# Attribute products of the next half chunk issued ahead of the gather of this one, in the edge-gated rounds of a graph network kernel

## Chip, cores, metric

The kernel runs on 1 core of one Trainium2 chip. The metric is the device time of one execution in microseconds (us), lower is better.

## What is computed

Four blocks of a graph network follow one another on 3125 nodes with 64 features and 53125 edges: a relational layer with a GRU, a signed graph convolution, a spline convolution, and a gated layer of five rounds. Only the last block is touched by the change. With `_leaky` as leaky ReLU of slope 0.1, `l` the round, `W1[l]` 64x128, `We1[l]` 32x64 and `We2[l]` 64x64, it is

```python
for l in range(5):
    h = _leaky(x @ W1[l] + b1[l]) @ W2[l] + b2[l]
    e = _leaky(edge_attr @ We1[l] + be1[l]) @ We2[l] + be2[l]
    msg = h[src] * e * dot_scale[l]
    agg = segment_sum(msg, dst, num_segments=n)
    out = x + agg * res_w[l]
    x = layernorm(out) * ln_g[l] + ln_b[l]
```

## The kernel before

Each round has two parts. `edge_gated_nodes` works on the nodes: it ends the round before (sums, layer norm) and computes the table `h` of this one, kept as three bf16 parts per row (`parts`). Then `edge_gated_pass` goes over the edges: they lie in 25 chunks (`CH`) of 25 tiles of 128 edges, and each chunk is done in two halves, k=0 with 13 tiles and k=1 with 12 (`EDGE_HALVES`). With these inputs there is one pass per round, so five passes, 125 chunks and 250 half chunks in the execution.

A half chunk goes through these steps. Names in brackets are functions of the pass:

- TensorE (`hidden`, L1791 and L1793): the edge attributes times `We1`, two banks of hidden values. It increments `hid_sum`.
- ScalarE (`bias`, L1772 and L1774): adds `be1` and moves the two banks to `hid_e` (shown as `parts` in the profile, as they share memory), then increments `hid_biased`.
- VectorE (`leak`, L1851): leaky ReLU in place, increments `hid_ready`.
- TensorE (`gates`, L1804): hidden values times `We2`, one fp32 product per tile (two instructions each in the profile), increments `gate_done`.
- TensorE (`gather`, L1812, its products in the helper at L720): the rows `h[src]` by products of one-hot matrices with the three table parts, 39 or 36 products, increments `gathered`.
- VectorE (`step`): adds `be2` to the gates (two instructions, L1873), multiplies them by the gathered rows (two instructions, L1880), which gives `msg`.
- VectorE: builds the one-hot matrix of the sources for the next chunk (`next_hot`, L703), then `leak` of the next half, then the one-hot matrix of the targets (`build_dst`, L710).
- TensorE (`scatter`, L1826): target one-hot times messages, into one bank per chunk. VectorE adds that bank to the node sums once a chunk (`add_sums`, L739).

Each engine works through its own list in the order in which it is written; semaphores tie the lists. The order on TensorE is written out in its `turn`: for half k, `gates` of k, `gather` of k, `hidden` of the next half, `scatter` of the half before. `hidden` waits for `hid_biased` of this half (its two banks have been read) and, for k=0 of a chunk, for `attr_loaded`. `gather` waits for `hot_ready` and for `msg_ready` of the half before. The order on VectorE, in `step`, is two adds, two multiplies, `next_hot`, `leak` of the next half, `build_dst`, and in k=1 `add_sums`. `sweep` runs the first chunk, then a loop of 11 turns with two chunks each, then the last two chunks. Transfers are issued by SyncE (`refill`), which waits for `hot_ready`, `hid_sum` and `dst_ready` of the chunk that last used the buffer.

The lines on which the prediction rests most are VectorE's waits:

```python
v.wait_ge(gate_done, times(c, U, k + 1))
...
v.wait_ge(gate_biased, times(c, U, k + 1))
v.wait_ge(gathered, times(c, U, k + 1))
```

Of the kernel before, what the change touches and what calls it, by code (L numbers as in the profile page):

```python
# [40 lines left out]
def gnn_kernel(nc, a, out):  # L41
    ctx = ExitStack()
    with ctx:
# [670 lines left out]
        def gather_tiles(masks, width, s, b0, b1, where):  # L714

            table = parts_of(masks * width)
            for b in range(b0, b1):
                for r in range(masks):
                    for k in range(PARTS):
                        m = nc.tensor.matmul(where(b - b0), hot_of(masks, s, r, b1 - b0)[0:TP, (b - b0) * SL:(b - b0 + 1) * SL],  # L720
                                             table[:, b, k, r * width:(r + 1) * width],
                                             start=(r == 0 and k == 0), stop=(r == masks - 1 and k == PARTS - 1))
            return m
# [20 lines left out]
        def times(c, per, plus=0):  # L744

            i, c0 = c
            return c0 * per + plus if i is None else i * (2 * per) + (c0 * per + plus)

        def later(c, d):
            return (c[0], c[1] + d)  # L750
# [5 lines left out]
        def sweep(eng, turn):  # L756

            turn((None, 0), 0)
            with eng.Fori(0, (CH - 3) // 2) as i:
                turn((i, 1), 1)  # L760
                turn((i, 2), 0)
            turn((None, CH - 2), 1)
            turn((None, CH - 1), 0)

        def is_first(c, k=0):
            return c[0] is None and c[1] == 0 and k == 0

        def past_end(c):
            return c[0] is None and c[1] >= CH

        def load_turns(c):

            return c[0] * 16 + 16 * (c[1] // 2 + 1) if c[0] is not None else 16 * (c[1] // 2 + 1)
# [950 lines left out]
        def edge_gated_pass(lev):  # L1724
# [4 lines left out]
            def groups(k):  # L1729

                return 4 - k

            def hid_at(k, g, odd_pair):
                return k + g if not odd_pair else 4 + g

            with nc.Block(no_gpsimd_drain=True) as block:
                @block.sync
                def _(sp):
                    def load_attr_t(c, q):
                        sp.dma_start(attr_t[:, q, :], attr_chunks[bass.ds(lev * CH + c, 1)].rearrange(  # L1740
                            "a p k -> (a p) k")).then_inc(attr_loaded[q], 16)

                    def refill(c, q):
                        before = later(c, -1)
                        sp.wait_ge(hot_ready, times(before, U))
                        load_codes(sp, src_rows, lev, chunk_no(c), q)
                        sp.wait_ge(hid_sum, times(before, U))
                        load_attr_t(chunk_no(c), q)
                        sp.wait_ge(dst_ready, times(before, U))
                        load_pay(sp, lev, chunk_no(c), q)  # L1750

                    for q in range(2):
                        load_attr_t(q, q)
                        load_codes(sp, src_rows, lev, q, q)
                        load_pay(sp, lev, q, q)
                    with sp.Fori(0, (CH - 3) // 2) as i:
                        refill((i, 2), 0)
                        refill((i, 3), 1)
                    refill((None, CH - 1), 0)
                    for q in range(2):  # L1760
                        sp.wait_ge(codes_loaded[q], 16 * (CH // 2 + 1 - q))
                        sp.wait_ge(pay_loaded[q], 16 * (CH // 2 + 1 - q))
                        sp.wait_ge(attr_loaded[q], 16 * (CH // 2 + 1 - q))
# [18 lines left out]
                @block.tensor  # L1782
                def _(pe):
                    def hidden(c, k):
                        n, g0, q = groups(k), 4 * k, c[1] % 2
                        if k == 0:
                            pe.wait_ge(attr_loaded[q], load_turns(c))
                        if not is_first(c, k):
                            pe.wait_ge(hid_biased, times(c, U, k))
                        pe.sem_inc(pe_seen, 1)  # L1790
                        nc.tensor.matmul(ps[:, HA, 0:n * SL], eg[0:D, C_WE1:C_WE1 + 2 * D],  # L1791
                                         attr_t[0:D, q, g0 * SL:(g0 + n) * SL], start=True, stop=True)
                        nc.tensor.matmul(ps[:, HB, 0:3 * SL], eg[D:2 * D, C_WE1:C_WE1 + 2 * D],  # L1793
                                         attr_t[D:2 * D, q, g0 * SL:(g0 + 3) * SL], start=True,
                                         stop=True).then_inc(hid_sum, 1)

                    def gates(c, k):
                        pe.wait_ge(hid_ready, times(c, U, k + 1))
                        if not is_first(c, k):
                            pe.wait_ge(gate_biased, times(c, U, k))  # L1800
                        pe.sem_inc(pe_seen, 1)
                        for t in range(units[k][1] - units[k][0]):
                            r = D * (t % 2)
                            m = nc.tensor.matmul(ps[:, EA + t % 2, (t // 2) * D:(t // 2 + 1) * D],  # L1804
                                                 hid_e[r:r + D, k, hid_at(k, t // 4, (t % 4) // 2), :],
                                                 eg[r:r + D, C_WE2:C_WE2 + D], start=True, stop=True)
                        m.then_inc(gate_done, 1)

                    def gather(c, k):
                        pe.wait_ge(hot_ready, times(c, U, k + 1))  # L1810
                        if not is_first(c, k):
                            pe.wait_ge(msg_ready, times(c, U, k))  # L1812
                        gather_tiles(1, D, k, *units[k],
                                     lambda t: ps[:, GA + t % 2, (t // 2) * D:(t // 2 + 1) * D]).then_inc(gathered, 1)

                    def scatter(c, k):

                        q = c[1] % 2
                        pe.wait_ge(dst_ready, times(c, U, k + 1))
                        pe.wait_ge(msg_ready, times(c, U, k + 1))  # L1820
                        if k == 0 and not is_first(c):
                            pe.wait_ge(acc_added, times(c, 1))
                        b0, b1 = units[k]
                        for t in range(b1 - b0):
                            r = D * (t % 2)
                            m = nc.tensor.matmul(ps[r:r + D, SA + q, 0:WIN],  # L1826
                                                 msg[:, k, (t % 2) * 7 * D + (t // 2) * D:(t % 2) * 7 * D + (t // 2 + 1) * D],
                                                 dsthot[:, k, t, :], start=(k == 0 and t < 2),
                                                 stop=(k == 1 and t >= b1 - b0 - 2))
                        m.then_inc(summed, 1)  # L1830

                    def turn(c, q):
                        for k in range(U):
                            gates(c, k)
                            gather(c, k)
                            ahead, k1 = later(c, (k + 1) // U), (k + 1) % U
                            if not past_end(ahead):
                                hidden(ahead, k1)
                            if not is_first(c, k):
                                scatter(later(c, k - 1), 1 - k)  # L1840

                    hidden((None, 0), 0)
                    sweep(pe, turn)
                    scatter((None, CH - 1), 1)

# [104 lines left out]
```

## Time and profile before

| what | value |
|---|---|
| time, median of 3 runs | 4337.75 us (4333.22 to 4341.92) |
| the profiled execution's own time | 4341.31 us |
| its span in the profile | 4339.3 us |
| mean granted TensorE clock over the span | 0.882 of full speed |
| TensorE busy | 3598.1 us (83%) |
| VectorE busy | 3360.4 us (77%) |
| ScalarE busy | 520.3 us (12%) |
| GpSimd busy | 761.6 us (18%) |
| the five edge passes | from 2440 us on, 322 to 323 us each |

The span starts at 0; the edge-gated rounds take what comes after about 2390 us. A time in the middle of the table is the sum over all instructions of an engine, so it tells how much work there is, not who waits. In the rows below, "x24" is the number of instructions that a row merges, the number ahead of it is their time from the first start to the last end, and what stands in brackets is the idle time of the engine ahead of it and who ended it. An idle time without a bracket is too short to be listed.

### The profile page before, as it was taken

The page shows a single profiled execution, that of the slowest core. Times are in us where ns is not written, and L with a number is a line of the kernel's source. Part 1 is how long each engine was busy: PE and PEld are TensorE (multiplying, and loading weights), DVE is VectorE, ACT ScalarE, POOL GpSimd, SP SyncE. Part 2 cuts the span into 40 slices and gives each one's busy share as a digit, 9 for nine tenths or more (in the row PEclk, how much of TensorE's full clock was granted, in tenths as well). Part 3 has the DMA queues.
Part 4 walks back from the last instruction along what each step waited for, and adds up shares of the span by engine and source line. Part 5 has one row for each costly group of instructions (what it writes and reads, how often), then busy time and mean ns, then how long its engine had stood idle before and what let it go on. Part 6 is the DMA issues. An engine that isn't in the chain of part 4 may idle for free. (4 is left out here: it accounts for less than half of the span.)

```text
span 4339.3 us, 126068 instructions
## 1 busy us (share of the span) xinstructions
PE 3598.1 (83%) x53730; PEld 3118.2 (72%) x53730; DVE 3360.4 (77%) x5122; ACT 520.3 (12%) x976; POOL 761.6 (18%) x476
## 2 busy tenths in 40 slices
PE   6759996996898996987885688788878887887886
PEld 4748986996898996776774477667757766775775
DVE  5648863994898896995991688778868877886987
ACT  1010002001101001001001211211121121112111
POOL 0838701830660750000000000000000000000000
PEclk9879995996899997997995699789969988996998
DMA  1223311330331431221226233033213313331331
GB/s 51 107 29 98 90 50 33 111 94 2 101 103 34 116 97 39 95 98 42 92 75 208 81 102 112 30 121 104 89 65 102 111 42 108 105 101 53 113 104 55
DMA packets 144094, 364.57 MB, mean 84 GB/s; under 512 B 40341, under 2 KB 76241, under 8 KB 143821
## 3 DMA queue, kind: packets, MB, share of 16 engines
q1 hardware_dynamic: 118264, 324.08, 22.9%
q10 hardware_dynamic: 12082, 31.04, 1.9%
q0 software_dynamic: 13600, 7.29, 1.4%
q8 instruction: 115, 1.88, 0.2%
q14 instruction: 33, 0.27, 0.0%
HBM read 327.45 MB, written 34.43 MB: 83 GB/s over the span
## 5 line engine op out<-in xcount | busy, mean ns | idle before, releaser
L720 PE MATMUL ps<-parts,hot 125*128 125x64 bf16 (+1 forms) x28125 | 1170.6, 202 | 86.2 <-DVE hot L703 86.2
L720 PEld LDWEIGHTS ps<-parts,hot 125*128 125x128 bf16 x28125 | 1078.9, 99 | 165.8 <-DVE hot L703 90.2
L710 DVE TENSOR_TENSOR dsthot<-iota,pay 128x952 f32<-128x952 f32 (+1 forms) x750 | 1090.8, 1454 | 21.0 <-PE ps L734 9.7
L734 PE MATMUL ps<-dsthot,msg 128*64 128x136 f32 (+1 forms) x7500 | 698.6, 284 | 48.8 <-DVE msg L859 48.7
L779 POOL DMA_INDIRECT attr_slots<-attr_in,addr x425 | 589.7, 1387 | 404.0 <-DMA attr_in<-in_edge_attr 275.8
L734 PEld LDWEIGHTS ps<-dsthot,msg 128*64 128x64 f32 (+1 forms) x7500 | 598.7, 154 | 82.0 <-issue 70.4
L1804 PE MATMUL ps<-acc,parts 64*128 64x64 f32 x6250 | 424.9, 280 | 211.7 <-DVE parts L1851 211.7
L1804 PEld LDWEIGHTS ps<-acc,parts 64*128 64x128 f32 x6250 | 397.2, 192 | 278.9 <-issue 278.9
L703 DVE TENSOR_SCALAR hot<-codes,code_p 128x768 bf16<-128x768 f16 (+3 forms) x950 | 521.1, 567 | 92.3 <-DMA codes<-src_rows 82.1
L1826 PEld LDWEIGHTS ps<-dsthot,msg 128*64 128x64 f32 x6250 | 367.8, 137 | 165.8 <-issue 158.4
L1826 PE MATMUL ps<-dsthot,msg 128*64 128x136 f32 x6250 | 431.4, 283 | 5.9 <-DVE dsthot L710 5.9
L1851 DVE SCALAR_TENSOR_TENSOR parts<-parts 128x896 f32<-128x896 f32 x250 | 256.3, 1025 | 112.1 <-ACT parts L1774 108.6
L1772 ACT ACTIVATE parts<-ps,acc 128x512 f32<-128x512 f32 x250 | 158.8, 635 | 1353.2 <-PE ps L1793 1353.2
L1873 DVE TENSOR_TENSOR msg<-ps,acc 128x448 f32<-128x448 f32 x500 | 263.6, 569 | 51.5 <-PE ps L1804 48.1
L1791 PE MATMUL ps<-hot,acc 64*128 64x512 f32 x500 | 266.5, 614 | 43.1 <-DMA hot<-attr_slots 43.1
L1711 POOL MEMSET acc<- 128x3261 f32 x5 | 14.1, 2817 | 1625.3 <-PE ps L1590 1533.6
L1880 DVE TENSOR_TENSOR msg<-ps,msg 128x448 f32<-128x448 f32 x500 | 263.9, 569 | 37.1 <-PE ps L720 11.9
L1793 PE MATMUL ps<-hot,acc 64*128 64x384 f32 x500 | 238.8, 559 | 0.0
L848 DVE TENSOR_TENSOR msg<-ps,pay 128x896 f32<-128x896 f32 x200 | 198.2, 991 | 8.6 <-PE ps L720 1.9
L844 DVE TENSOR_TENSOR msg<-ps,pay 128x832 f32<-128x832 f32 x100 | 99.0, 990 | 63.5 <-PE ps L720 60.6
L631 PE MATMUL ps<-acc,hot 125*128 125x100 f32 x850 | 112.8, 297 | 36.6 <-issue 22.4
L1774 ACT ACTIVATE parts<-ps,acc 128x384 f32<-128x384 f32 x250 | 143.2, 573 | 0.0
(270 smaller groups left out, 2776.3 us busy)
## 6 DMA issues: line engine op xcount, KB each, us to landing
codes<-src_rows SPq DMA_DIRECT2D x225, 800.0 KB
hot<-attr_slots SPq DMA_DIRECT2D x125, 448.0 KB
codes<-rel_rows SPq DMA_DIRECT2D x50, 800.0 KB
pay<-pay_dram SPq DMA_DIRECT2D x275, 75.0 KB
attr_slots<-y ACTq DMA_DIRECT2D x1, 11200.0 KB
codes<-attr_slots SPq DMA_DIRECT2D x25, 448.0 KB
attr_slots<-dsthot ACTq DMA_DIRECT2D x25, 448.0 KB
attr_slots<-attr_in,addr POOLq DMA_INDIRECT x425
```

What stands on the lines that cost most here:

```text
L703: m = nc.vector.tensor_scalar(hot_of(masks, s, r, b1 - b0), codes[:, q, b0 * SL:b1 * SL], code_p[:, r:r + 1], None, ALU.is_equal)
L710: return nc.vector.tensor_tensor(dsthot[:, s, 0:n, :], iota[:].unsqueeze(1).to_broadcast([128, n, WIN]), pay[:, q, 0, b0:b1].unsqueeze(2). ...
L720: m = nc.tensor.matmul(where(b - b0), hot_of(masks, s, r, b1 - b0)[0:TP, (b - b0) * SL:(b - b0 + 1) * SL], table[:, b, k, r * width:(r + 1 ...
L734: m = nc.tensor.matmul(o, lhs(b - b0), dsthot[:, s, b - b0, :], start=begin, stop=end)
L779: nc.gpsimd.indirect_dma_start(out=attr_slots[:, :], out_offset=bass.IndirectOffsetOnAxis(ap=addr[:, c, t:t + 1], axis=0), in_=attr_in[:, ...
L1791: nc.tensor.matmul(ps[:, HA, 0:n * SL], eg[0:D, C_WE1:C_WE1 + 2 * D], attr_t[0:D, q, g0 * SL:(g0 + n) * SL], start=True, stop=True)
L1793: nc.tensor.matmul(ps[:, HB, 0:3 * SL], eg[D:2 * D, C_WE1:C_WE1 + 2 * D], attr_t[D:2 * D, q, g0 * SL:(g0 + 3) * SL], start=True, stop=True ...
L1804: m = nc.tensor.matmul(ps[:, EA + t % 2, (t // 2) * D:(t // 2 + 1) * D], hid_e[r:r + D, k, hid_at(k, t // 4, (t % 4) // 2), :], eg[r:r + D ...
L1826: m = nc.tensor.matmul(ps[r:r + D, SA + q, 0:WIN], msg[:, k, (t % 2) * 7 * D + (t // 2) * D:(t % 2) * 7 * D + (t // 2 + 1) * D], dsthot[:, ...
L1851: nc.vector.scalar_tensor_tensor(t, t, 0.1, t, ALU.mult, ALU.max).then_inc(hid_ready, 1)
L1873: m = nc.vector.tensor_tensor(ms[j], rows(EA, j), eg[:, C_BE2:C_BE2 + D].unsqueeze(1).to_broadcast([128, ns[j], D]), op=ALU.add)
L1880: m = nc.vector.tensor_tensor(ms[j], rows(GA, j), ms[j], op=ALU.mult)
```

## The change

In `turn` of TensorE the call of `hidden` for the next half now stands ahead of the call of `gather`:

```diff
                     def turn(c, q):
                         for k in range(U):
                             gates(c, k)
-                            gather(c, k)
                             ahead, k1 = later(c, (k + 1) // U), (k + 1) % U
                             if not past_end(ahead):
                                 hidden(ahead, k1)
+                            gather(c, k)
                             if not is_first(c, k):
                                 scatter(later(c, k - 1), 1 - k)
```

On TensorE, in the body of the loop over chunks, two halves stood like this before. L1804 are the gates, L720 the gather, L1791 and L1793 the attribute products, L1826 the scatter:

```order
L1804 MATMUL ps<-acc,parts 128x64 x13
L720 MATMUL ps<-parts,hot 128x64 x39
L1791 MATMUL ps<-hot,acc 128x384
L1793 MATMUL ps<-hot,acc 128x384
L1826 MATMUL ps<-dsthot,msg 64x136 x12
L1798 REGISTER_ALU
L1804 MATMUL ps<-acc,parts 128x64 x12
L720 MATMUL ps<-parts,hot 128x64 x36
L1787 ISA
L1791 MATMUL ps<-hot,acc 128x512
L1793 MATMUL ps<-hot,acc 128x384
```

The same place on TensorE now:

```order
L1804 MATMUL ps<-acc,parts 128x64 x13
L1791 MATMUL ps<-hot,acc 128x384
L1793 MATMUL ps<-hot,acc 128x384
L720 MATMUL ps<-parts,hot 128x64 x39
L1826 MATMUL ps<-dsthot,msg 64x136 x12
L1798 REGISTER_ALU
L1804 MATMUL ps<-acc,parts 128x64 x12
L1787 ISA
L1791 MATMUL ps<-hot,acc 128x512
L1793 MATMUL ps<-hot,acc 128x384
L720 MATMUL ps<-parts,hot 128x64 x36
```

The two attribute products have moved from behind the 39 (36) gather products to ahead of them; gates and scatter stand where they stood. The order on VectorE, ScalarE, GpSimd and SyncE is the same in both kernels, and so is the number of instructions. The last half of a pass has no next one, so 49 of its 50 gathers get products ahead of them.

## Rows read from the trace of the kernel before

**Rows 1.** Waits over the whole span: engine, line, releaser, total us, times, longest.

```profile
DVE parts L1851 <- ACT parts L1774: 108.6, 192, 1.6
DVE msg L1880 <- PE ps L720: 11.9, 12, 1.2
```

**Rows 2.** Timeline, pass 2, from one `leak` to the next: start, us, instruction, idle.

```profile
2909.56 1.09 DVE L1851 SCALAR_TENSOR_TENSOR parts<-parts 128x896 f32<-128x896 f32 x1 [0.64 <-ACT parts L1774]
2910.57 1.85 DVE L710 TENSOR_TENSOR dsthot<-iota,pay 128x1632 f32<-128x1632 f32 x1
2910.80 1.74 PE L1804 MATMUL ps<-acc,parts 64*128 64x64 f32 x26 [0.72 <-DVE parts L1851]
...
2912.47 1.31 PE L720 MATMUL ps<-parts,hot 125*128 125x64 bf16 x39
...
2912.66 1.09 DVE L1873 TENSOR_TENSOR msg<-ps,acc 128x448 f32<-128x448 f32 x2
...
2913.71 0.59 PE L1791 MATMUL ps<-hot,acc 64*128 64x384 f32 x1
...
2913.89 1.09 DVE L1880 TENSOR_TENSOR msg<-ps,msg 128x448 f32<-128x448 f32 x2
...
2914.56 1.61 PE L1826 MATMUL ps<-dsthot,msg 128*64 128x136 f32 x24
2914.68 0.58 ACT L1772 ACTIVATE parts<-ps,acc 128x384 f32<-128x384 f32 x1 [5.15 <-PE ps L1793]
...
2914.90 0.64 DVE L703 TENSOR_SCALAR hot<-codes,code_p 128x1664 bf16<-128x1664 f16 x1
2915.16 0.57 ACT L1774 ACTIVATE parts<-ps,acc 128x384 f32<-128x384 f32 x1
2915.76 0.96 DVE L1851 SCALAR_TENSOR_TENSOR parts<-parts 128x768 f32<-128x768 f32 x1 [0.22 <-ACT parts L1774]
```

**Rows 3.** Timeline, the half after that, up to its `leak`.

```profile
2916.87 1.56 PE L1804 MATMUL ps<-acc,parts 64*128 64x64 f32 x24 [0.70 <-DVE parts L1851]
...
2918.36 1.22 PE L720 MATMUL ps<-parts,hot 125*128 125x64 bf16 x36
...
2919.51 0.69 PE L1791 MATMUL ps<-hot,acc 64*128 64x512 f32 x1
...
2919.69 1.02 DVE L1880 TENSOR_TENSOR msg<-ps,msg 128x384 f32<-128x384 f32 x2
...
2920.56 1.83 PE L1826 MATMUL ps<-dsthot,msg 128*64 128x136 f32 x26
2920.63 0.61 DVE L703 TENSOR_SCALAR hot<-codes,code_p 128x1536 bf16<-128x1536 f16 x1
...
2921.96 1.09 DVE L1851 SCALAR_TENSOR_TENSOR parts<-parts 128x896 f32<-128x896 f32 x1 [0.72 <-ACT parts L1774]
```

**Rows 4.** Timeline, the next two halves of the loop: gates behind its jump, then two `leak`.

```profile
2923.29 1.74 PE L1804 MATMUL ps<-acc,parts 64*128 64x64 f32 x26 [0.90 <-DVE parts L1851]
...
2928.34 0.96 DVE L1851 SCALAR_TENSOR_TENSOR parts<-parts 128x768 f32<-128x768 f32 x1
...
2934.45 1.09 DVE L1851 SCALAR_TENSOR_TENSOR parts<-parts 128x896 f32<-128x896 f32 x1 [0.64 <-ACT parts L1774]
```

**Rows 5.** Timeline, a half in pass 2 whose gather is slower.

```profile
2971.80 1.09 DVE L1851 SCALAR_TENSOR_TENSOR parts<-parts 128x896 f32<-128x896 f32 x1 [0.72 <-ACT parts L1774]
...
2973.18 1.74 PE L1804 MATMUL ps<-acc,parts 64*128 64x64 f32 x26 [0.94 <-DVE parts L1851]
...
2974.85 1.79 PE L720 MATMUL ps<-parts,hot 125*128 125x64 bf16 x39
...
2979.44 0.96 DVE L1851 SCALAR_TENSOR_TENSOR parts<-parts 128x768 f32<-128x768 f32 x1 [1.04 <-ACT parts L1774]
```

**Rows 6.** Timeline of TensorE, second half of pass 5.

```profile
3994.65 1.60 PE L1804 MATMUL ps<-acc,parts 64*128 64x64 f32 x24 [2.24 <-DVE parts L1851]
3996.18 2.10 PE L720 MATMUL ps<-parts,hot 125*128 125x64 bf16 x36
```

## The prediction

> **What bounds the kernel now.** I first read the busy shares: TensorE is busy for 83% of the span and VectorE for 77% (the table), so neither is full by itself, and the question is which chain goes round in the passes. So I took the waits [rows 1] and then the timeline of one cycle. The reader should look at who is waited for. `leak` (L1851) waits for ScalarE 192 times, 108.6 us in all. The multiplies (L1880) wait for the gather only 12 times, 11.9 us.
>
> The timeline shows a loop over three engines [rows 2, 3]. A `leak` releases the gates 1.24 us after its start (2910.80 − 2909.56). Behind the gates TensorE does the gather, then the attribute products; ScalarE starts when they are through (2914.68) and the next `leak` starts as ScalarE ends (2915.76). VectorE's own work lies beside this: adds at 2912.66, multiplies at 2913.89, one-hot at 2914.90. It is ready for `leak` 0.22 us too early in that half and 0.72 us too early in the next one. So two paths lead from the gates to the next `leak`, almost equally long: gather, attribute products, ScalarE; and adds, multiplies, one-hot. The first wins by 0.2 to 0.7 us. The multiplies need the gather, and it ends (2912.47 + 1.31 = 2913.78) just ahead of their start at 2913.89, so the second path has no slack toward the gather.
>
> **What the change does to these paths.** It adds and removes nothing; it puts the attribute products on the second path and takes the gather off the first. The first path falls far below the second. What is late next is the gather, and behind its wait stand on VectorE the multiplies, the one-hot, the `leak` and with it all gates. I lay both halves out from one `leak` start, at the durations of the rows.
>
> Half with 13 tiles: gates start at 1.24, and the next product on TensorE starts 1.67 later (2912.47 − 2910.80), at 2.91. The attribute products hold TensorE for 0.85 (2914.56 − 2913.71), so the gather starts at 3.76 and ends at 5.07. From the last product to VectorE I take 0.12, as between the gates' end at 2912.54 and the adds at 2912.66: multiplies at 5.19. One-hot 1.01 later (2914.90 − 2913.89), at 6.20, and it takes 0.64: `leak` at 6.84. Before, it was 6.20 (2915.76 − 2909.56): **+0.64 us**. Behind the loop's jump the gates start at 1.33 (2923.29 − 2921.96), so `leak` comes at 6.93 against 6.38 before (2928.34 − 2921.96) [rows 3, 4]: **+0.55 us**.
>
> Half with 12 tiles [rows 3]: gates at 1.11 (2916.87 − 2915.76), next product at 2.60, attribute products 1.05 (2920.56 − 2919.51), gather from 3.65 to 4.87, multiplies at 4.99, one-hot at 5.93, `leak` at 6.54. Before it was 6.20 (2921.96 − 2915.76) and 6.11 (2934.45 − 2928.34) [rows 4]: **+0.34 and +0.43 us**.
>
> A pass has 25 intervals of the first kind and 24 of the second: 25 × 0.595 + 24 × 0.385 = 24.1 us, five passes 121 us. Instructions on VectorE don't follow one another without any gap; 0.02 us at each interval's extra joint adds 5. So **+126 us**. Other work covered: the adds end long before the gather does in both halves, `build_dst` (1.85 us from 2910.57) ends at about 2.9 after the `leak`, ahead of the adds, as now. The scatter is not pushed into the path: it starts at 5.00 and needs 1.61, while the next gates start at 6.84 + 1.11 = 7.95. ScalarE works 1.3 us earlier, into free banks. SyncE gets `hid_sum` earlier and issues the attribute load earlier; no transfer gets later by more than the cycle does. I cost these at nothing. What would bare them: the scatter has 1.34 us to spare, and each us by which it took longer than that would delay the gates by as much.
>
> At the start of a pass, where the 12 waits of the multiplies lie [rows 1], TensorE runs at its low clock; products and gather both take longer there, in the old path as in the new one. I keep the same price.
>
> **The clock** is a cost that no row of this order shows. The idle time ahead of the gates, now 0.70 to 0.94 us, grows: with scatter ends at 6.61 and 6.63 and the next gates at 7.95 and 7.78 it is 1.34 and 1.15. After an idle time of 0.94 the granted clock fell from the upper to the lower level once in pass 2 [rows 5] and in the same manner once in pass 3, out of some 55 halves behind the jump of the loop. After 2.24 us of idle at the upper level (gates 1.60 us) the gather came at the lower one, 2.10 instead of 1.22 [rows 6], the only such case. A fall costs 7.64 (2979.44 − 2971.80) instead of 6.38, 1.26 us; attribute products and gather both lie in the new path, so I keep that. Lower end: no more falls than now, 0. Upper end: every one of the 245 halves, +309 us. I take one half in ten, above the 4% of the nearest row, since both new idle times lie beyond it: (24 − 2) × 1.26 = **+28 us**.
>
> Here a page speaks as well. The Trainium skill, "TensorE: Matmul & The Clock Gate", section "A second HAM failure mode: psum-queue depth-cycling", says that an engine which idles shortly and often between groups of products can swing between the two clock levels and lose throughput so. This trace agrees only in a small way, with two falls in 250 halves; by the page's rule the swings would be the normal case, and the time that of the rival below.
>
> **Sum.** 126 + 28 = 154. The profiled execution took 4341.3 us, 3.6 above the median of the runs, so 4495.3, and against the median **4492 us**, 3.6% slower.
>
> **Rivals.**
>
> - *The clock falls often.* The idle times of 1.15 to 1.34 us lie about a quarter of the way from 0.94 (4%) to 2.24 us (always). By that a quarter of the halves falls, 64 of them: 126 + 62 × 1.26 = 204, **4542 us**. [...]
> - *Faster: the attribute products cost the gather nothing.* If they ran inside the gates' own gaps, the multiplies would not wait, and only the waits for ScalarE would go: up to 108.6 us [rows 1], **4229 us**. The point that decides is how much the gather is delayed: beyond 0.22 us in the first half and 0.71 us in the second VectorE's path grows longer than the old one. The rows give 0.85 and 1.05 us, and the gates already have a product each 0.07 us (1.74/26) without a gap. This is unlikely.
> - *Half of each.* With a delay of some 0.4 us the gain of the second half pays for the first: **4340 us**, no change. That would also be the outcome if the order of products had no effect on when the semaphore of the gather comes.
> - *A smaller loss.* The products behind the gates start sooner than those behind the gather do, or a part of the gather overlaps them; 0.2 us off each half gives 245 × 0.2 = 49 less, and with no falls **4415 us**.
>
> **How the numbers follow.** Forecast (4440 to 4525) 0.66, clock falls often (4525 and above) 0.20, smaller loss 0.07, no change 0.03, faster 0.04. The range leaves out the faster cases, no change, the lowest of the smaller losses and the far end of the clock: 4435 to 4585. Differences within 0.2% are about what a measurement of this kernel can't tell from no change. Faster 0.04, same 0.03, slower 0.93.
>
> **What would show it.** In the profile after: the waits of `leak` for ScalarE are gone or nearly so; L1880 waits for L720 in about all of the 245 halves, 0.9 to 1.1 us each, some 240 us in all; the idle time ahead of the gates is near 1.15 and 1.34 us; two chunks take about 26.9 us instead of 24.9; the durations of L1873, L1880, L703 and L710 are unchanged. Wrong would be: L1880 without waits, a scatter or a transfer that ends a wait instead of the gather, or a granted clock in the passes well under 0.95 (the clock rival).

## The result, and the profile after

| what | value |
|---|---|
| time after, median of 4 runs | 4463.24 us (4458.78 to 4467.59) |
| time before, median of 4 runs | 4337.64 us |
| ratio | 1.029, 95% interval 1.0272 to 1.0307 |
| the profiled execution's own time, span | 4458.78 us, 4456.8 us |
| mean granted TensorE clock | 0.871 (0.882 before) |

The change costs 125.6 us. The forecast was 4492 us, in the range 4435 to 4585. The waits of the kernel after, over the whole span, against [rows 1]:

```profile
PE ps L1804 <- DVE parts L1851: 300.9, 250, 5.2
DVE msg L1880 <- PE ps L720: 291.2, 245, 2.9
DVE msg L1873 <- PE ps L1804: 49.0, 65, 3.4
```

L1880 now waits for the gather in 245 halves, as many as have products ahead of the gather. The wait of L1851 for ScalarE is down from 108.6 us to one of 0.2 us. So the pace passed from one path to the other. The timeline of the kernel after, over two undisturbed halves, against [rows 2, 3]:

```profile
2934.40 1.08 DVE L1851 SCALAR_TENSOR_TENSOR parts<-parts 128x896 f32<-128x896 f32 x1
...
2935.63 1.63 PE L1804 MATMUL ps<-acc,parts 64*128 64x64 f32 x25 [1.04 <-DVE parts L1851]
...
2937.03 0.56 PE L1793 MATMUL ps<-hot,acc 64*128 64x384 f32 x1
...
2937.10 0.27 PE L1804 MATMUL ps<-acc,parts 64*128 64x64 f32 x1
...
2938.01 1.31 PE L720 MATMUL ps<-parts,hot 125*128 125x64 bf16 x39
...
2938.61 0.57 ACT L1774 ACTIVATE parts<-ps,acc 128x384 f32<-128x384 f32 x1
...
2939.43 1.09 DVE L1880 TENSOR_TENSOR msg<-ps,msg 128x448 f32<-128x448 f32 x2 [0.84 <-PE ps L720]
2940.43 0.64 DVE L703 TENSOR_SCALAR hot<-codes,code_p 128x1664 bf16<-128x1664 f16 x1
2940.99 0.95 DVE L1851 SCALAR_TENSOR_TENSOR parts<-parts 128x768 f32<-128x768 f32 x1
...
2942.09 1.56 PE L1804 MATMUL ps<-acc,parts 64*128 64x64 f32 x24 [1.23 <-DVE parts L1851]
...
2944.46 1.22 PE L720 MATMUL ps<-parts,hot 125*128 125x64 bf16 x36
...
2945.79 1.02 DVE L1880 TENSOR_TENSOR msg<-ps,msg 128x384 f32<-128x384 f32 x2 [1.00 <-PE ps L720]
...
2947.25 1.08 DVE L1851 SCALAR_TENSOR_TENSOR parts<-parts 128x896 f32<-128x896 f32 x1
...
2954.02 0.95 DVE L1851 SCALAR_TENSOR_TENSOR parts<-parts 128x768 f32<-128x768 f32 x1
...
2960.28 1.08 DVE L1851 SCALAR_TENSOR_TENSOR parts<-parts 128x896 f32<-128x896 f32 x1
```

The reader should see three things. ScalarE is through at 2939.18, 1.8 us ahead of the `leak` at 2940.99. L1880 starts 0.11 us behind the end of the gather (2939.32). And leak to leak takes 6.59, 6.26, 6.77 and 6.26 us, 25.88 for two chunks: 0.99 more than before, where the sum of the prediction had 1.96. Now the same kernel where the clock falls:

```profile
3332.60 0.95 DVE L1851 SCALAR_TENSOR_TENSOR parts<-parts 128x768 f32<-128x768 f32 x1
...
3333.70 1.55 PE L1804 MATMUL ps<-acc,parts 64*128 64x64 f32 x24 [1.23 <-DVE parts L1851]
...
3336.66 2.10 PE L720 MATMUL ps<-parts,hot 125*128 125x64 bf16 x36
...
3338.87 1.02 DVE L1880 TENSOR_TENSOR msg<-ps,msg 128x384 f32<-128x384 f32 x2 [2.46 <-PE ps L720]
...
3340.33 1.09 DVE L1851 SCALAR_TENSOR_TENSOR parts<-parts 128x896 f32<-128x896 f32 x1
```

The windows of that stretch (busy us and counts by engine, then the granted clock, DMA share, GB/s):

```profile
3331.00:3335.00 4.00, 2.77 (x48) 2.54 (x47) 3.96 (x5) 0.00 (x0) 0.00 (x0) 1.00 0.77 294
3335.00:3339.00 4.00, 4.00 (x49) 2.60 (x49) 1.54 (x4) 1.16 (x2) 0.00 (x0) 0.57 0.00 0
3339.00:3343.00 4.00, 3.01 (x52) 2.78 (x49) 4.00 (x5) 0.00 (x0) 0.00 (x0) 1.00 0.00 0
```

The gates are still at the upper level (1.55 us), the products and the gather behind them at the lower one (2.10 instead of 1.22), and leak to leak is 7.73 us instead of 6.26. Behind the first three intervals of each pass, 48 of 230 contain such a fall after, and 2 before.

The starts of all L1851 rows give the whole account, as sums over the 245 intervals from leak to leak. Mean us of an interval and count:

| interval | before | after |
|---|---|---|
| behind the leak of 896, undisturbed | 6.289, x113 | 6.612, x108 |
| behind the leak of 768, undisturbed | 6.149, x115 | 6.260, x74 |
| behind the leak of 896, clock fell | 7.66, x2 | 8.30, x7 |
| behind the leak of 768, clock fell | none | 7.66, x41 |
| first three of each pass, sum | 122.0 us | 126.8 us |

The order alone makes 115 × 0.323 + 115 × 0.111 = 50 us (the interval behind the jump of the loop is mostly 6.68 to 6.69 us rather than 6.77, and the last one of a pass, which builds no one-hot, is 6.03). The falls after cost 7 × 1.69 + 41 × 1.40 = 69 us, those before 3, so 66. The starts of the passes add 5. Together 121 us, which is the whole difference over these 245 intervals. The two profiled spans differ by 117.5 us: another 5 lie between the passes, and ahead of the first pass, where the kernels are the same, the execution after was 8 us shorter.

### The profile page after: what moved, and what is told of

Same layout as the page of the kernel before. It is cut to its first block and busy times, and to the rows that moved or that the text cites. A ratio compares the mean times of both kernels' runs of the same rounds, so it can differ in the third digit from the quotient of the medians.

```text
span 4456.8 us, 126068 instructions
## 1 busy us (share of the span) xinstructions
PE 3620.1 (81%) x53730; PEld 3133.8 (70%) x53730; DVE 3340.9 (75%) x5122; ACT 519.7 (12%) x976; POOL 764.8 (17%) x476
## 5 line engine op out<-in xcount | busy, mean ns | idle before, releaser
L720 PEld LDWEIGHTS ps<-parts,hot 125*128 125x128 bf16 x28125 | 1115.7, 101 | 336.6 <-issue 241.9
L720 PE MATMUL ps<-parts,hot 125*128 125x64 bf16 (+1 forms) x28125 | 1208.8, 205 | 87.8 <-DVE hot L703 86.7
L710 DVE TENSOR_TENSOR dsthot<-iota,pay 128x952 f32<-128x952 f32 (+1 forms) x750 | 1091.2, 1455 | 20.1 <-PE ps L734 9.0
L1804 PE MATMUL ps<-acc,parts 64*128 64x64 f32 x6250 | 427.4, 280 | 300.9 <-DVE parts L1851 300.9
L1804 PEld LDWEIGHTS ps<-acc,parts 64*128 64x128 f32 x6250 | 399.5, 193 | 363.2 <-issue 363.1
L703 DVE TENSOR_SCALAR hot<-codes,code_p 128x768 bf16<-128x768 f16 (+3 forms) x950 | 522.6, 569 | 97.2 <-DMA codes<-src_rows 87.2
L1880 DVE TENSOR_TENSOR msg<-ps,msg 128x448 f32<-128x448 f32 x500 | 263.9, 569 | 291.8 <-PE ps L720 291.2
L1826 PE MATMUL ps<-dsthot,msg 128*64 128x136 f32 x6250 | 437.5, 286 | 5.9 <-DVE dsthot L710 5.9
L1826 PEld LDWEIGHTS ps<-dsthot,msg 128*64 128x64 f32 x6250 | 373.8, 139 | 21.3 <-DVE dsthot L710 7.2
L1791 PE MATMUL ps<-hot,acc 64*128 64x512 f32 x500 | 282.0, 649 | 45.0 <-DMA hot<-attr_slots 45.0
L1873 DVE TENSOR_TENSOR msg<-ps,acc 128x448 f32<-128x448 f32 x500 | 263.5, 569 | 52.4 <-PE ps L1804 49.0
L1851 DVE SCALAR_TENSOR_TENSOR parts<-parts 128x896 f32<-128x896 f32 x250 | 254.6, 1018 | 0.2 <-ACT parts L1774 0.2
L1793 PE MATMUL ps<-hot,acc 64*128 64x384 f32 x500 | 247.2, 579 | 0.0
L1774 ACT ACTIVATE parts<-ps,acc 128x384 f32<-128x384 f32 x250 | 143.2, 573 | 0.0
L618 POOL TENSOR_TENSOR acc<-parts,codes 125x1700 f32<-125x1700 bf16 x25 | 127.5, 5134 | 62.2 <-issue 58.8
```

The lines of the kernel that those rows point to most:

```text
L703: m = nc.vector.tensor_scalar(hot_of(masks, s, r, b1 - b0), codes[:, q, b0 * SL:b1 * SL], code_p[:, r:r + 1], None, ALU.is_equal)
L710: return nc.vector.tensor_tensor(dsthot[:, s, 0:n, :], iota[:].unsqueeze(1).to_broadcast([128, n, WIN]), pay[:, q, 0, b0:b1].unsqueeze(2). ...
L1826: m = nc.tensor.matmul(ps[r:r + D, SA + q, 0:WIN], msg[:, k, (t % 2) * 7 * D + (t // 2) * D:(t % 2) * 7 * D + (t // 2 + 1) * D], dsthot[:, ...
L1851: nc.vector.scalar_tensor_tensor(t, t, 0.1, t, ALU.mult, ALU.max).then_inc(hid_ready, 1)
L1873: m = nc.vector.tensor_tensor(ms[j], rows(EA, j), eg[:, C_BE2:C_BE2 + D].unsqueeze(1).to_broadcast([128, ns[j], D]), op=ALU.add)
L1880: m = nc.vector.tensor_tensor(ms[j], rows(GA, j), ms[j], op=ALU.mult)
```

## Experiments

Four questions: was ScalarE's path the bound before and free after, how much of the loss is the clock, why is the order cheaper than predicted, and which order would pay. Medians of the kernel before beside them were 4333.5 to 4336.4 us.

**Is ScalarE in the loop?** One more ScalarE instruction per half, in the kernel after and in the one before:

```diff
+                        nc.scalar.activation(wide[:, k * 384:(k + 1) * 384], ps[:, HB, 0:3 * SL], ACT.Identity,
+                                             bias=eg[:, C_BE1:C_BE1 + 1])
                         nc.scalar.activation(flat(hid_e[:, k, 4:7, :]), ps[:, HB, 0:3 * SL], ACT.Identity,
```

> The changed kernel with one more ScalarE instruction of 384 columns (0.57 us) per half ahead of the one that releases leak; its output goes to scratch and is not used. Theory (ScalarE's path now ends 1.8 us ahead of the leak): same time, 4463 us within 0.2%, and L1851 still waits for ScalarE hardly at all. Rival (ScalarE is still in the loop, with the gather only added to it): 0.57 us in each of 245 halves, +140 us, about 4600 us.

> The kernel before with the same added ScalarE instruction of 0.57 us per half. Theory (gather, attribute products, ScalarE is the longer path in three of four halves, and level with VectorE's in the fourth): nearly the whole 0.57 us comes through, 0.45 to 0.57 us in 245 halves, +110 to +140 us, 4450 to 4480 us, and the longer idle time ahead of the gates may add clock falls to that. Rival (VectorE alone sets the pace of before and the waits of leak are harmless): same time within 0.2%.

After: 4463.16 us, unchanged, and the undisturbed intervals are the same to 0.01 us (6.60 and 6.26); its profiled execution, at 4470.27 us, has 56 falls instead of 48. Before: 4480.85 us, ratio 1.0331 (1.0312 to 1.0351), 147 us more. The profile there:

```profile
DVE parts L1853 <- ACT parts L1776: 241.6, 246, 2.1
...
2922.18 0.57 ACT L1774 ACTIVATE wide<-ps,acc 128x384 f32<-128x384 f32 x1
2922.64 0.58 ACT L1776 ACTIVATE parts<-ps,acc 128x384 f32<-128x384 f32 x1
2923.26 0.96 DVE L1853 SCALAR_TENSOR_TENSOR parts<-parts 128x768 f32<-128x768 f32 x1 [0.69 <-ACT parts L1776]
```

The added instruction (L1774 here) lasts 0.57 us, but the next one starts 0.46 us behind its start, so it lengthens ScalarE's path by 0.46 to 0.48 us. That is what comes through: the undisturbed intervals grow from 6.289 to 6.751 and from 6.149 to 6.621 us, 107 us in 230 halves. The clock falls in 21 of these halves instead of 2, some 32 us more, and the starts of the passes add 9: 149 us in the profiled execution. So in the kernel before ScalarE's time comes through in full, and after the change it has slack.

**How much is the clock?** Products of no use behind each scatter keep TensorE busy ahead of the gates. With them the waits for the gather stay and only the clock changes:

```diff
+                    def filler(n):
+                        w = flat(parts_of(D)[:, 0])
+                        for _ in range(n):
+                            nc.tensor.matmul(ps[:, HB, 0:128], w[:, 0:128], w[:, 64:192], start=True, stop=True)
...
                             if not is_first(c, k):
                                 scatter(later(c, k - 1), 1 - k)
+                            if not past_end(ahead):
+                                pe.wait_ge(hid_biased, times(ahead, U, k1 + 1))
+                                filler(12)
```

> The changed kernel with 12 products of bf16 (128 columns) of no use behind each scatter, into a bank that ScalarE has already read; they lie in the idle time of 1.04 to 1.23 us ahead of the gates and do no part of the computation. Theory (half of the loss is the clock: 48 falls of the granted clock behind the longer idle time, 1.4 us each): the falls go or nearly go, the waits of L1880 stay at about 0.9 us each, and the time is about 66 us less, 4397 us (4385 to 4415). Rival (the clock costs nothing, all the loss is the wait for the gather): 4463 us, or more by what the filler delays the gates.

> The changed kernel with 6 products of no use instead of 12 behind each scatter; idle time ahead of the gates about 0.65 to 0.85 us, which is what the kernel before has. Theory (a fall comes when the idle time ahead of the gates is about 1 us or more): as good as with 12, 4375 to 4395 us, no falls or a few. Rival (it is the total of useless work that counts, half of it brings half): about 4424 us with some 25 falls.

> Control for after_filler12: the kernel before with 8 products of bf16 of no use behind each scatter. Theory (the filler gains only by the clock falls that it prevents, and before has 3 of them): 0 to 5 us less, same within 0.2%. Rival (the filler gains by something else than the falls, as it did 78 us in the changed kernel): 20 us or more less.

Behind the first three intervals of each pass neither run has a fall, and the undisturbed intervals are those of the kernel after (6.61 and 6.26 us). With 12 products the changed kernel takes 4384.87 us, ratio 1.0121 (1.0100 to 1.0142); with 6 it takes 4382.47 us, 1.0115 (1.0098 to 1.0131). The waits in the run with 12 are these (its lines are shifted: L1888 is L1880, L1859 is L1851):

```profile
DVE msg L1888 <- PE ps L720: 219.5, 250, 2.8
PE ps L1804 <- DVE parts L1859: 114.4, 244, 4.4
```

and one half of it:

```profile
2964.29 0.84 PE L1835 MATMUL ps<-parts 125*128 125x128 bf16 x12
2964.49 0.95 DVE L1859 SCALAR_TENSOR_TENSOR parts<-parts 128x768 f32<-128x768 f32 x1
2965.36 2.00 DVE L710 TENSOR_TENSOR dsthot<-iota,pay 128x1768 f32<-128x1768 f32 x1
...
2965.59 1.55 PE L1804 MATMUL ps<-acc,parts 64*128 64x64 f32 x24 [0.45 <-DVE parts L1859]
```

The filler (0.84 us) lies wholly in what was idle time, 1.23 us without it and 0.45 with it, and the gates start 1.10 us behind the `leak` as ever. So useless work on TensorE makes this kernel 1.7% faster (1.029 to 1.0115 and 1.0121). Half the filler does as much as the whole, with an idle time of 0.6 to 0.8 us ahead of the gates. Whether it is the shorter idle time or the added work that prevents the falls is not separated by these runs. The length of the idle time alone does not decide: with 1.23 us the kernel after fell in 41 of 115 halves, with 1.17 to 1.25 us `before_act_twice` fell in 9 of 115. Why the order with the products behind the gather falls less stays open. The kernel before, with 8 products, takes 4329.83 us, ratio 0.9993 (0.9983 to 1.0002): no difference that can be told, as it had few falls to lose. What is left with the filler, 49 us (4382.5 against 4333.5), is the cost of the order, as the account by intervals has it (50).

**Why the order costs less than predicted.** The second product was moved back behind the gather (as `hidden_b`, also called once ahead of the first turn), with 6 filler products kept so that the clock plays no part:

```diff
                                 hidden(ahead, k1)
                             gather(c, k)
+                            if not past_end(ahead):
+                                hidden_b(ahead, k1)
```

> after_filler6 (no clock falls, 4382 us) with only the first of the two attribute products (bank HA, rows 0 to 63) ahead of the gather and the second (bank HB, rows 64 to 127) behind it. Theory (the two products run side by side on the two halves of the rows, so one alone delays the gather as long as both, 0.85 to 1.05 us): no gain, 4375 to 4390 us, L1880 still waits 0.84 and 1.00 us. Rival (they share the engine and each holds it for half of that time): the gather is late by only 0.4 to 0.5 us, the waits of L1880 halve, 40 to 60 us less, about 4333 us.

The waits of L1880 are exactly what they were with both products ahead, 0.84 and 1.00 us, as the theory says:

```profile
2960.39 0.86 PE L1791 MATMUL ps<-hot,acc 64*128 64x384 f32 x2
...
2961.19 1.31 PE L720 MATMUL ps<-parts,hot 125*128 125x64 bf16 x39
2962.43 0.91 PE L1796 MATMUL ps<-hot,acc 64*128 64x384 f32 x2
2962.61 1.09 DVE L1894 TENSOR_TENSOR msg<-ps,msg 128x448 f32<-128x448 f32 x2 [0.84 <-PE ps L720]
...
2963.86 0.57 ACT L1774 ACTIVATE parts<-ps,acc 128x384 f32<-128x384 f32 x1
2964.46 0.96 DVE L1865 SCALAR_TENSOR_TENSOR parts<-parts 128x768 f32<-128x768 f32 x1 [0.21 <-ACT parts L1774]
```

From the start of the gates to that of the gather it is 2.38 us here with one product (2961.19 − 2958.81), as it was with both: they run side by side. But the time is 4510.11 us, ratio 1.0401 (1.0384 to 1.0419), not 4382: I had left out that ScalarE starts only when the second product is through, which now takes another 0.91 us behind a late gather. `leak` waits for ScalarE again, 0.21 and 0.49 us, and the old path is longer than in either kernel: undisturbed intervals of 6.96 and 6.81 us, and 150 us instead of 125 in the first three of the passes. The part of the expectation on the wait held, the one on the time did not.

**An order that pays.** Two runs. The first put the products of the next half behind the scatter:

```diff
                             gather(c, k)
+                            if not is_first(c, k):
+                                scatter(later(c, k - 1), 1 - k)
                             ahead, k1 = later(c, (k + 1) // U), (k + 1) % U
                             if not past_end(ahead):
                                 hidden(ahead, k1)
-                            if not is_first(c, k):
-                                scatter(later(c, k - 1), 1 - k)
```

> The order of before with one edit: the attribute products stand behind the scatter, so a half is gates, gather, scatter, attribute products. Theory (two paths from gates to leak; the change lengthened VectorE's path by the products it put ahead of the gather): here the gather is where it was before, the products lie in the idle time ahead of the gates, ScalarE works a whole half ahead, so the waits of L1851 for ScalarE and those of L1880 for L720 both go. By the rows leak to leak is then 5.9 and 5.4 us instead of 6.2, some 1 us a chunk less, about 4210 us against 4337, and the clock falls no more than twice. Rival (TensorE is full: with the products the scatter ends too late and delays the gates): leak to leak stays at 6.2 or above, 4330 us or more, with waits of L1873 for L1804.

It took 5135.83 us, ratio 1.1848 (1.1823 to 1.1872). The expectation was a mistake of mine: what stands last in a turn stands directly ahead of the gates that need it, so products, ScalarE and `leak` all lie open between scatter and gates. Undisturbed intervals are 7.74 and 7.92 us. That is less than half of the 802 us: behind idle times of 2.2 to 2.7 us the clock fell in 179 of 230 halves, which cost some 400 us. Rows of such a half, whose gates take 2.83 us:

```profile
3000.60 2.83 PE L1804 MATMUL ps<-acc,parts 64*128 64x64 f32 x24 [2.32 <-DVE parts L1851]
...
3010.40 1.09 DVE L1851 SCALAR_TENSOR_TENSOR parts<-parts 128x896 f32<-128x896 f32 x1 [3.28 <-ACT parts L1774]
```

The second issues the products of the half after next there:

```diff
-                            ahead, k1 = later(c, (k + 1) // U), (k + 1) % U
-                            if not past_end(ahead):
-                                hidden(ahead, k1)
                             if not is_first(c, k):
                                 scatter(later(c, k - 1), 1 - k)
+                            ahead = later(c, 1)
+                            if not past_end(ahead):
+                                hidden(ahead, k)
 
                     hidden((None, 0), 0)
+                    hidden((None, 0), 1)
```

> The kernel before, with the attribute products of the half after next behind the scatter (both halves of chunk 0 ahead of the first turn). In hidden_last the products of the next half stood directly ahead of the gates that need them, with ScalarE and leak between, so that run did not try the order that its expectation described; this one does. Theory (VectorE's path from gates to leak is shorter by 0.2 to 0.7 us once ScalarE is out of the loop and the gather is not delayed): waits of L1851 and of L1880 both gone, leak to leak 5.9 and 5.4 us, 113 to 140 us less, about 4210 us. Rival (TensorE is full at 6.8 and 6.4 us a half): leak to leak 6.2 or more, 4330 us or more, gates late.

It took 4195.16 us, ratio 0.9681 (0.9665 to 0.9697): 3.2% faster than before and the fastest of all runs. One half of it (L1874, L1881 and L1852 are L1873, L1880 and L1851):

```profile
2969.36 0.69 PE L1791 MATMUL ps<-hot,acc 64*128 64x512 f32 x1
...
2969.56 0.95 DVE L1852 SCALAR_TENSOR_TENSOR parts<-parts 128x768 f32<-128x768 f32 x1
...
2970.66 1.55 PE L1804 MATMUL ps<-acc,parts 64*128 64x64 f32 x24 [0.18 <-DVE parts L1852]
...
2972.15 1.22 PE L720 MATMUL ps<-parts,hot 125*128 125x64 bf16 x36
2972.34 1.02 DVE L1874 TENSOR_TENSOR msg<-ps,acc 128x384 f32<-128x384 f32 x2
...
2973.48 1.02 DVE L1881 TENSOR_TENSOR msg<-ps,msg 128x384 f32<-128x384 f32 x2
2974.42 0.61 DVE L703 TENSOR_SCALAR hot<-codes,code_p 128x1536 bf16<-128x1536 f16 x1
2974.94 1.09 DVE L1852 SCALAR_TENSOR_TENSOR parts<-parts 128x896 f32<-128x896 f32 x1
```

No VectorE row waits here, leak to leak is 5.38 us and the idle time ahead of the gates is 0.18 us. Nowhere does `leak` wait for ScalarE or L1881 for the gather. The half with 13 tiles takes 5.89 us, or 6.25 behind the jump of the loop, where L1874 still waits 0.50 us for the gates. The idle times ahead of the gates are 0.18 to 0.46 us, and outside the starts of the passes the clock doesn't fall. The sum of the 245 intervals is 137 us less than before, which is the gain.

The last run adds 60 products of no use ahead of the two calls of `hidden` at the start of a pass of two_ahead and 36 behind them.

> two_ahead, and at the start of each pass 60 products of no use ahead of the first attribute products and 36 behind them, while the first loads land. Theory (the first halves of a pass run at the low clock, leak to leak 8 to 9 us instead of 6, because TensorE has idled 8 us): they run at the upper clock, 3 to 6 us less per pass, 15 to 30 us below two_ahead. Rival (the idle time behind the first attribute products lets the clock fall again at once): same as two_ahead within 0.2%.

It took 4206.37 us, ratio 0.9708 (0.9692 to 0.9725), 11 us above two_ahead. The first three intervals of a pass are shorter, 19.7 us together against 21.2, 1.5 us a pass and not the 3 to 6 expected; the 36 filler products, which hold TensorE for 2.18 us ahead of the first gates, are in this figure. The 60 ahead of the first attribute products cost more. From the last `leak` of a pass to the first attribute product of the next one it is 70.8 to 77.1 us with them and 69.2 to 70.9 without, and to the next first `leak` 310.1 us in the four transitions together, against 297.0. So 13 us are lost there and 8 gained in the intervals. What is left of the 11 us stays open; the two profiled spans differ by only 2 us (4200.3 and 4202.4).

## Why the prediction was right, and where not

- *The mechanism*: held. The waits of `leak` for ScalarE went, L1880 waits in all 245 halves, nothing else became late (L1873 waits 49.0 us for the gates, 48.1 before). The ScalarE runs show both paths from the side: 0.47 us more per half comes through in full before, and not at all after.
- *The cost of the order*, +126 us predicted: measured +50, by the account of intervals and by the filler runs (+49). The term was sized 2.5 times too large, in three steps that add up. The attribute products start inside the gates, not behind them: L1793 at 2937.03, ahead of the last gate at 2937.10, so gates' start to gather's start is 2.38 us and not 1.67 + 0.85 = 2.52; in the other half it is 2.37 and not 2.54. The prediction had set both durations end to end, from rows of an order in which other products stood behind and ahead. The one-hot L703 and the `leak` overlap by 0.08 us each time (2940.43 to 2940.99 is 0.56, the duration 0.64), where I had added a joint; the rows before show such an overlap already, as L710 starts 1.01 us behind a `leak` of 1.09 (2910.57 − 2909.56). And the end of the gather releases L1880 after 0.11, not 0.12. That is 0.25 us in 6.84 and 0.28 in 6.54; over 125 and 120 intervals it makes 65 us and the joint 5, 70 of the 76 us by which the term was too large. It weighs so much because the effect itself is small: what counts is the new path minus the old one. The rival of the *smaller loss*, with 0.07, had this mechanism (products that start sooner) and sized it at 0.2 us a half; its 4415 us is missed because it came with no falls of the clock.
- *The clock*, +28 us predicted with 24 falls: measured +66, with 48 falls at 1.40 to 1.69 us. The choice of one half in ten was too low, by 38 us; the rival's 64 falls (78 us) were 12 too high, so the rival sized this term better than the forecast. Its total of 4542 us isn't in the result, as its order term was mine. A fall was priced at 1.26 us and costs 1.40 to 1.69. The granted clock of the passes behind their first three intervals, 0.99 to 1.00 before, is 0.93 to 0.96, about at the 0.95 named as a sign of the rival.
- *The sum*: 154 against 125.6. Two terms missed in opposite directions, 76 us too much and 38 too little, and that they partly cancel is luck. A range from 4435 was wide enough for it.
- *The idle time ahead of the gates*, 1.15 and 1.34 us predicted, is 1.04 to 1.13 and 1.23. Of the 0.25 and 0.28 us by which the intervals are shorter, 0.14 and 0.17 bring the scatter forward too, and 0.11 is left.
- *The signs named ahead*: L1880's waits are 0.84 and 1.00 us in undisturbed halves (0.9 to 1.1 predicted), but only about 0.5 behind the jump of the loop, where L1873 has waited 0.50 for the gates; in all they are 219.5 us without falls (240 predicted) and 291 with them; two chunks 25.88 us (26.9 predicted).
- The Trainium skill, "TensorE: Matmul & The Clock Gate", section "A second HAM failure mode: psum-queue depth-cycling", was cited for swings of the clock by short, frequent idle times. The trace agrees in part: 48 falls in 230 halves, all behind idle times of 1.13 to 1.23 us, against 2 before, both behind 0.94. The swings are one half in five, not the normal case that the prediction read from it.

## What to carry to other kernels

When a loop over several engines is bound by one of two nearly equal paths, lay both out from one event and price a reordering by the longest path after it minus the longest before it: here durations that were each right to 0.2 us made a cost of 50 us look like 126. An instruction moved ahead must not pass what another engine waits for next; the slack to look for is the idle time of the engine itself, here behind the scatter, and the distance ahead has to grow until the instruction fits there. And a longer idle time on TensorE can have a second price, the clock, here 66 us: fill it with useful work, or test with useless work what it costs.

## What the runs showed of the hardware

- In the kernel after, the granted clock fell from its upper level (2.4 GHz) to the lower (1.2 GHz) in 41 of the 115 halves with an idle time of 1.23 us ahead of the gates and in 7 of the 40 with 1.13 to 1.14 us; with 1.05 us or less it did so in none of 75. The length is not all: in `before_act_twice` idle times of 1.17 to 1.41 us came ahead of 21 falls in some 225 halves. With six extra products of 128 columns per half (0.51 us) ahead of the gates there were no falls.
- A fall lengthened a half of the kernel after by 1.40 to 1.69 us on average.
- Two fp32 products on rows 0 to 63 and rows 64 to 127 take as long together as one alone: with 384 columns each the gather starts 2.38 us behind the start of the gates in both cases. They start while the last of the gates are still being issued (2937.03 against 2937.10).
- A ScalarE instruction on 384 columns that lasts 0.57 us lengthened a row of such instructions by 0.46 to 0.48 us.
